# A graph step kernel: layer normalisation on GpSimd and ScalarE, fewer fillers, last tile stored in halves

### What is the reference?

```python
# x [16, 512, 128], adj [512, 512]; 8 Euler steps, dt = 1/8
h0 = maximum(layernorm(x), 0)                  # eps 1e-5, over the last axis
h = h0 @ fc_in_w.T + fc_in_b
alph = sigmoid(alpha)[:, None]
w_eff = w * clip(d, 0, 1) @ w.T
repeat 8 times:
    ax = adj @ h
    f = alph * 0.5 * (ax - h) + h @ w_eff - h + h0
    h = h + dt * f
out = x + h
```

### Which lines change?

The opening fillers go from 25 to 22, and the three groups among the R products from 5, 5 and 8 to 4 each. The copy of R's third and fourth powers moves from VectorE to ScalarE, the high part of the first transposed tile from ScalarE to VectorE. The small chain from statistics to rstd goes to GpSimd, with the reciprocal left on VectorE and the root on ScalarE; batch 1 is normalised on ScalarE in two passes (x minus mean, then times rstd), batch 0 on VectorE. ScalarE copies x0T whole from PSUM first and takes its high part from that copy. The low part of C's even half moves from GpSimd to VectorE. The last tile's addition is made in two halves, by batch: the first is stored from ScalarE's queue, the second from SyncE's.

```diff
 EPS = 1e-5
 GIANT = STEPS // 2

-WARM_UP = 25
-FILL_R = (5, 5, 8)
+WARM_UP = 22
+FILL_R = (4, 4, 4)


 def shell_blocks(t_count):
...
             for b in range(NB):
                 sp.dma_start(xs[:, b], x_rows[b]).then_inc(x_in[b], 16)
             sp.dma_start(b_rows[:], fc_b.partition_broadcast(P)).then_inc(b_in, 16)
-            for t in range(T):
+            for t in range(T - 1):
                 sp.wait_ge(y_set, t + 1)
                 sp.dma_start(out[:, t], y[:, t]).then_inc(stored, 16)
-            sp.wait_ge(stored, 16 * T)
+            sp.wait_ge(y_set, T + 1)
+            sp.dma_start(out[:, T - 1, 1], y[:, T - 1, 1]).then_inc(stored, 16)
+            sp.wait_ge(stored, 16 * (T + 1))

         @block.gpsimd
         def _(pool):
...
                 nc.gpsimd.tensor_tensor(diag_blocks[:, s, :], ident[:], diag[:, s:s + 1].to_broadcast([P, P]),
                                         ALU.mult).then_inc(diag_set, 1)

-            pool.wait_ge(C_hi_set, 1)
-            nc.gpsimd.tensor_tensor(C_lo[:, 0], C[:, 0], C_hi[:, 0].bitcast(F32), ALU.subtract).then_inc(C_even_lo_set, 1)
+            pool.wait_ge(ln_chain, 1)
+            nc.gpsimd.tensor_tensor(halves[:], stats[:, :, 1:3], stats[:, :, 4:6], ALU.add)
+            nc.gpsimd.tensor_tensor(apart[:], stats[:, :, 1], stats[:, :, 4], ALU.subtract).then_inc(ln_chain, 1)
+            pool.wait_ge(ln_chain, 2)
+            nc.gpsimd.tensor_scalar(mean[:], halves[:, :, 0], 0.5, None, ALU.mult)
+            nc.gpsimd.tensor_tensor(apart_sq[:], apart[:], apart[:], ALU.mult).then_inc(ln_chain, 1)
+            pool.wait_ge(ln_chain, 3)
+            nc.gpsimd.tensor_scalar(apart_sq[:], apart_sq[:], D / 4.0, None, ALU.mult)
+            nc.gpsimd.tensor_scalar(minus_mean[:], mean[:], -1.0, None, ALU.mult).then_inc(ln_chain, 1)
+            pool.wait_ge(ln_chain, 4)
+            nc.gpsimd.tensor_tensor(apart_sq[:], apart_sq[:], halves[:, :, 1], ALU.add).then_inc(ln_chain, 1)
+            pool.wait_ge(ln_chain, 5)
+            nc.gpsimd.tensor_scalar(var_eps[:], apart_sq[:], 1.0 / D, EPS, ALU.mult, ALU.add).then_inc(ln_chain, 1)
+            pool.wait_ge(ln_chain, 7)
+            nc.gpsimd.tensor_tensor(newton[:], var_eps[:], rstd0[:], ALU.mult).then_inc(ln_chain, 1)
+            pool.wait_ge(ln_chain, 8)
+            nc.gpsimd.tensor_tensor(newton[:], newton[:], rstd0[:], ALU.mult).then_inc(ln_chain, 1)
+            pool.wait_ge(ln_chain, 9)
+            nc.gpsimd.tensor_scalar(newton[:], newton[:], -0.5, 1.5, ALU.mult, ALU.add).then_inc(ln_chain, 1)
+            pool.wait_ge(ln_chain, 10)
+            nc.gpsimd.tensor_tensor(rstd[:], newton[:], rstd0[:], ALU.mult).then_inc(ln_chain, 1)

             for t in range(T):
                 pool.wait_ge(q_set, NB * (t + 1))
...
                 nc.scalar.activation(LT_hi[:, k, :], ps_st[k % 2][:], ACT.Copy).then_inc(LT_hi_set, 1)

             def x0_high(b):
-                act.wait_ge(normed_set, b + 1)
+                act.wait_ge(normed_sets[b], 1)
                 nc.scalar.activation(x0_hi[:, b], normed[:, b], ACT.Relu).then_inc(x0_hi_set, 1)

             def x0T_high(b):
-                act.wait_ge(x0T_done, b + 1)
-                nc.scalar.activation(x0T_hi[:, b], ps_x0T[b][:], ACT.Relu).then_inc(x0T_hi_set, 1)
+                act.wait_ge(x0T_set, b + 1)
+                nc.scalar.activation(x0T_hi[:, b], x0T[:, b], ACT.Copy).then_inc(x0T_hi_set, 1)

             def l2_high(m):
                 act.wait_ge(L2T_done, m + 1)
...
                 nc.scalar.activation(ZT_hi[:, b], ps_z[b][:], ACT.Copy).then_inc(Z_hi_set, 1)

             def x0T_whole(b):
-                act.wait_ge(x0T_lo_set, b + 1)
+                act.wait_ge(x0T_done, b + 1)
                 nc.scalar.activation(x0T[:, b], ps_x0T[b][:], ACT.Relu).then_inc(x0T_set, 1)

             def first_s_high(b):
...
                 ins.then_inc(G_set, 1)

             l_column(0)
-            lt_high(0)
+            act.wait_ge(R_done, 3)
+            nc.scalar.activation(R[:, 3:5, :], ps_tp[1][:, 0:2 * P], ACT.Copy).then_inc(R_set, 1)
             l_high(0)
             l_column(1)
             l_row(1)
...
             lt_high(2)
             l_high(3)
             g_whole(0)
-            act.wait_ge(ln_chain, 5)
+            act.wait_ge(ln_chain, 6)
             nc.scalar.activation(std[:], var_eps[:], ACT.Sqrt).then_inc(std_set, 1)
+            for t in range(T):
+                nc.scalar.activation(centered[:, t, :], xs[:, 1, t, :], ACT.Identity,
+                                     bias=minus_mean[:, T + t:T + t + 1]).then_inc(centered_set, 1)
             lt_high(3)
+            for t in range(T):
+                act.wait_ge(centered_set, t + 1)
+                if t == 0:
+                    act.wait_ge(ln_chain, 11)
+                ins = nc.scalar.activation(normed[:, 1, t, :], centered[:, t, :], ACT.Copy, scale=rstd[:, T + t:T + t + 1])
+            ins.then_inc(normed1_set, 1)
+            x0T_whole(0)
             x0T_high(0)
+            x0T_whole(1)
+            x0T_high(1)
             x0_high(0)
-            x0T_whole(0)
-            x0T_high(1)
             x0_high(1)
-            x0T_whole(1)
             l2_high(0)
             l2_high(1)
             first_s_high(0)
...
             for s in range(GIANT - 1):
                 for t in range(T):
                     s_high(s, t)
+            act.wait_ge(y_set, T)
+            nc.scalar.dma_start(out[:, T - 1, 0], y[:, T - 1, 0]).then_inc(stored, 16)

         @block.tensor
         def _(pe):
...
                     i = b * T + t
                     ins = nc.vector.tensor_scalar(normed[:, b, t, :], xs[:, b, t, :], mean[:, i:i + 1], rstd[:, i:i + 1],
                                                   ALU.subtract, ALU.mult)
-                ins.then_inc(normed_set, 1)
+                ins.then_inc(normed_sets[b], 1)

             def x0_low(b):
+                dve.wait_ge(normed_sets[b], 1)
                 dve.wait_ge(x0_hi_set, b + 1)
                 relu_lo(x0_lo[:, b], normed[:, b], x0_hi[:, b]).then_inc(x0_lo_set, 1)

             def x0T_low(b):
                 dve.wait_ge(x0T_hi_set, b + 1)
-                relu_lo(x0T_lo[:, b], ps_x0T[b][:], x0T_hi[:, b]).then_inc(x0T_lo_set, 1)
+                lo_part(x0T_lo[:, b], x0T[:, b], x0T_hi[:, b]).then_inc(x0T_lo_set, 1)

             def l2_low(m):
                 dve.wait_ge(L2T_hi_set, m + 1)
...
             powers_of_r(2, 2, 2)
             dve.wait_ge(gate_set, 1)
             make_l(0)
-            powers_of_r(3, 3, 4)
             first_row_of_l()
+            dve.wait_ge(LT_done, 1)
+            nc.vector.tensor_scalar(LT_hi[:, 0, :], ps_st[0][:], 1.0, None, ALU.mult).then_inc(LT_hi_set, 1)
+            lt_low(0)
+            make_l(1)
+            l_low(0)
             dve.wait_ge(dt_ident_set, 1)
             dve.wait_ge(R_set, 2)
             add_c(in_turn(r_terms(0, 2), r_terms(1, 1)))
-            make_l(1)
-            lt_low(0)
-            l_low(0)
             make_l(2)
             statistics(0)
             lt_low(1)
...
             add_c(r_terms(3, 4))
             lt_low(2)
             l_low(2)
-            dve.wait_ge(ln_chain, 1)
-            nc.vector.tensor_tensor(halves[:], stats[:, :, 1:3], stats[:, :, 4:6], ALU.add)
-            nc.vector.tensor_tensor(apart[:], stats[:, :, 1], stats[:, :, 4], ALU.subtract).then_inc(ln_chain, 1)
-            dve.wait_ge(ln_chain, 2)
-            nc.vector.tensor_scalar(mean[:], halves[:, :, 0], 0.5, None, ALU.mult)
-            nc.vector.tensor_tensor(apart_sq[:], apart[:], apart[:], ALU.mult).then_inc(ln_chain, 1)
-            dve.wait_ge(ln_chain, 3)
-            nc.vector.scalar_tensor_tensor(apart_sq[:], apart_sq[:], D / 4.0, halves[:, :, 1], ALU.mult,
-                                           ALU.add).then_inc(ln_chain, 1)
-            dve.wait_ge(ln_chain, 4)
-            nc.vector.tensor_scalar(var_eps[:], apart_sq[:], 1.0 / D, EPS, ALU.mult, ALU.add).then_inc(ln_chain, 1)
             dve.wait_ge(std_set, 1)
             nc.vector.reciprocal(rstd0[:], std[:]).then_inc(ln_chain, 1)
-            dve.wait_ge(ln_chain, 6)
-            nc.vector.tensor_tensor(newton[:], var_eps[:], rstd0[:], ALU.mult).then_inc(ln_chain, 1)
-            dve.wait_ge(ln_chain, 7)
-            nc.vector.scalar_tensor_tensor(newton[:], newton[:], -0.5, rstd0[:], ALU.mult, ALU.mult).then_inc(ln_chain, 1)
-            dve.wait_ge(ln_chain, 8)
-            nc.vector.scalar_tensor_tensor(rstd[:], newton[:], 1.5, rstd0[:], ALU.add, ALU.mult).then_inc(ln_chain, 1)
-            dve.wait_ge(ln_chain, 9)
             lt_low(3)
             l_low(3)
+            dve.wait_ge(ln_chain, 11)
             normalize(0)
-            normalize(1)
             add_fr(0)
             add_fr(1)
             x0T_low(0)
+            x0T_low(1)
             x0_low(0)
-            x0T_low(1)
             x0_low(1)
             add_c(in_turn(r_terms(6, 7), r_terms(4, 7), r_terms(2, 2)))
```

(26 more changed lines are left out.)

### What did one profiled run look like?

The page is one execution under the profiler, slowest core; times in us unless marked ns, Lnnn a source line. Parts: engine busy times, 40 slices in busy tenths (PEclk is TensorE's granted clock), DMA queues, the critical chain, the costliest instruction groups (busy, mean ns, idle before and its releaser), DMA issues.

```text
span 70.9 us, 1138 instructions; the slowest of 8 cores (70.2 to 70.9 us)
## 1 busy us (share of the span) xinstructions
PE 65.7 (93%) x411; PEld 56.4 (80%) x411; DVE 52.6 (74%) x149; ACT 25.6 (36%) x60; POOL 7.1 (10%) x16
## 2 busy tenths in 40 slices
PE   4999999999999869999999999999999999999920
PEld 4987487888648458867999888888899999999910
DVE  1447998997799979999999998697882850870530
ACT  5741779943006385685143001021120620540000
POOL 5180000000000000000070004043040000000000
PEclk9999999999999999999999999999999999999998
DMA  0978940000000000000000000000000000000142
GB/s 1 192 178 250 266 150 0 0 9 0 5 0 0 0 0 5 0 0 0 0 9 0 0 0 0 0 0 0 0 0 0 0 9 0 0 0 0 55 168 73
DMA packets 2021, 2.43 MB, mean 34 GB/s; under 512 B 224, under 2 KB 1504, under 8 KB 2016
## 3 DMA queue, kind: packets, MB, share of 16 engines
q1 hardware_dynamic: 2016, 2.36, 11.9%
HBM read 1.84 MB, written 0.52 MB: 33 GB/s over the span
## 4 chain that ended last, share of the span: by engine, by line
PE 92%; issue 2%; DVE 1%
PE ps_acc L321 11%; PE ps_acc L320 11%; PE ps_acc L319 10%; PE ps_acc L325 5%; PE ps_tp L321 5%; PE ps_tp L319 5%; PE ps_tp L320 5%; PE ps_st L320 4%; PE ps_st L321 4%; PE ps_st L319 4%; PE ps_acc L362 4%; PE ps_acc L370 4%; PE ps_acc L367 4%; PE ps_tp L403 3%; PE ps_tp L330 3%; PE ps_st L354 2%
## 5 line engine op out<-in xcount | busy, mean ns | idle before, releaser
L265 ACT ACTIVATE S_hi<-S 128x256 fp32r<-128x256 f32 x12 | 5.0, 418 | 19.5 <-DVE S L597 19.5
L321 PE MATMUL ps_acc<-S_hi,L2T_lo 128*128 128x256 f32 x32 | 8.9, 280 | 0.0
L320 PE MATMUL ps_acc<-S_lo,L2T_hi 128*128 128x256 f32 x32 | 8.9, 279 | 0.0
L319 PE MATMUL ps_acc<-S_hi,L2T_hi 128*128 128x256 f32 x32 | 8.9, 279 | 0.0
L621 DVE SCALAR_TENSOR_TENSOR C<-R,C 128x128 f32<-128x128 f32 x25 | 7.1, 324 | 0.3
L507 DVE TENSOR_TENSOR S_lo<-S,S_hi 128x256 fp32r<-128x256 f32 (+1 forms) x14 | 7.0, 506 | 0.3 <-ACT S_hi L265 0.3
L320 PEld LDWEIGHTS ps_acc<-S_lo,L2T_hi 128*128 128x128 f32 x32 | 6.0, 188 | 0.0
L319 PEld LDWEIGHTS ps_acc<-S_hi,L2T_hi 128*128 128x128 f32 x32 | 6.0, 187 | 0.0
L321 PEld LDWEIGHTS ps_acc<-S_hi,L2T_lo 128*128 128x128 f32 x32 | 6.0, 188 | 0.0
L325 PE MATMUL ps_acc<-warm 128*128 128x128 bf16 x43 | 4.7, 288 | 1.0 <-DVE warm L639 1.0
L325 PEld LDWEIGHTS ps_acc<-warm 128*128 128x128 bf16 x43 | 4.3, 137 | 1.3 <-DVE warm L639 1.0
(11 more groups left out here) (145 smaller groups left out, 165.2 us busy)
## 6 DMA issues: line engine op xcount, KB each, us to landing
xs<-x_rows SPq DMA_DIRECT2D x2, 256.0 KB, 6.2
out<-y SPq DMA_DIRECT2D x4, 128.0 KB, 2.1
adj_sb<-adj_shell SPq DMA_DIRECT2D x1, 320.0 KB, 5.4
adj_sb<-adj_column SPq DMA_DIRECT2D x1, 256.0 KB, 3.9
adj_sb<-adj_row SPq DMA_DIRECT2D x1, 192.0 KB, 3.9
adj_sb<-adj_shell SPq DMA_DIRECT2D x1, 192.0 KB, 6.2
mats<-matrices SPq DMA_DIRECT2D x1, 128.0 KB, 6.2
cols<-columns SPq DMA_DIRECT2D x1, 67.0 KB, 1.8
```

Of the source, the lines that this page charges most:

```text
L265: nc.scalar.activation(S_hi[(s + 1) % 2][:, t], S[:, t], ACT.Copy).then_inc(S_hi_set, 1)
L319: nc.tensor.matmul(o, a[0], b[0], start=start, stop=False)
L320: nc.tensor.matmul(o, a[0], b[1], start=False, stop=False)
L321: return nc.tensor.matmul(o, a[1], b[0], start=False, stop=stop)
```

### What were the times without the change?

| | before |
|---|---|
| median of 3 runs | 72.69 us |
| profiled execution | 72.65 us |
| span of its slowest core (core 1) | 70.9 us |
| spans of the 8 cores | 70.2 to 70.9 us |
| granted TensorE clock, mean by core | 0.997 to 1.0 |
| TensorE busy | 65.7 us, 93% |
| VectorE busy | 52.6 us, 74% |
| ScalarE busy | 25.6 us, 36% |
| GpSimd busy | 7.1 us, 10% |
| chain that ended last | TensorE 92%, issue 2%, VectorE 1% |

### What was predicted before the run?

TensorE, busy for 93% of the span, was taken to set the end. Fillers at the start 0.5, idle time 1.06 and a shorter way 0.05 summed to 1.6 us, so 72.69 goes to 71.1 us, range 70.6 to 71.7.

### Did it help?

New time over old: 0.9916, so faster.

The changed kernel took 0.9916 of the time before (95% interval 0.9897 to 0.9934), with 72.68 us before over 20 executions: 0.6 us faster, which makes 72.07 us, where 71.1 (70.6 to 71.7) had been forecast. That ratio leaves out eleven of this kernel's 20 executions and none of the 20 of before: ten in which one or two cores were over a microsecond longer than the rest, and one of 78.04 us in which four cores were granted a clock of 0.84 to 0.88. The ten took 72.94 to 73.44 us, more than the kernel before, and the median over all 20 is 72.97 us. So in half of its executions the changed kernel is slower and not faster; why the long cores come about is part of what follows.

A forecast was written before the change was run, and what follows sets the result against it.

The forecast's parts named there:

- waits for x0T: TensorE's idle time in the chain, 0.35 and 0.71 us: both should go once ScalarE copies PSUM at once, gaining 1.06 us.
- pace of the matmuls: TensorE's matmuls behind the start and the waits: the sum held no term for a change of their pace.
- way to the first transposes: Ahead of the first transposes: a shorter way gives up to 0.1 us more, entered in the sum as 0.05.
- the prediction's adverse case: GpSimd's twelve small dependent operations take 0.65 us apiece, transposes of the normalised rows come 1.9 later: 73.5 us; slower 0.04.
- The fillers: Fillers at TensorE's start: 0.34, 0.11 and 0.2 us from three groups, less 0.15 to 0.2 handed back: 0.5 us.
- If that step stays where it is in time: TensorE's clock step-up, read just before the last eight fillers: if its time holds, slower earlier products hand back 0.15 to 0.2 us.
- The last tile in halves: Last store: halves cost about 0.1 us of adding and save at most as much in the transfer: nil.
- C's split back on VectorE: Ahead of q: VectorE takes the split (about 0.65 us), six C terms of 2.53 us shrink; about half a microsecond slack left.

### Why was the prediction wrong?

**The outcome.** The kernel got 0.6 us faster because ScalarE copies x0T whole as soon as TensorE has made it, which brought a later mark of TensorE's work, the second product of b (`make_g`), 1.51 us nearer to the transposes of the normalised rows. It got only 0.6 us faster because 0.68 us of that went to matmuls that start 2 to 3% further apart because their operands lie at shifted SBUF addresses, and 0.35 us to a longer chain ahead of those transposes. The forecast of 1.6 us, to 71.1, had neither loss. That is the step that failed: it summed the fillers and the waits that would go, and took every matmul behind them, and the way ahead of them, as unchanged or a little better. And the 0.6 us hold only for half of the executions; in the other half one or two cores got over a microsecond longer, and the kernel took 72.94 to 73.44 us beside 72.68 before.

**The waits for x0T: right in kind, the term too small.** The prediction took 0.35 and 0.71 us of idle time from the chain, 1.06 in all. Measured were 1.51: the two groups of eight products, 1.13 us each, also closed up into one piece of 1.78 us. With this order alone in the kernel before, and nothing else changed, it took 71.89 us beside 72.96, so this gain needs no relief of VectorE.

**What was missing: the pace of the matmuls.** The prediction let the 37 us from the second product of b to the last add stand as they were; they took 37.92 us and not 37.24. The change put a tensor of 32 bytes and one of 2,048 bytes a partition ahead of the states in SBUF, and from there on matmuls of 256 columns started every 120.0 ns instead of 117.7, those of 512 columns in q every 233.3 instead of 226.8. Allocated last instead, the same two tensors gave 117.7 and 226.8 and 37.24 us for the stretch; and an unused tensor of 32 bytes at that place in the kernel before cost it 0.79% (73.34 us against 72.70). This is the largest thing that the forecast lacked. The Trainium skill, page "SBUF — State Buffer", section "Specifications (TRN2)", gives 16-byte cachelines, with a penalty for each crossing to a new one; a shift of 32 bytes keeps every operand where it was with respect to those, so by that rule the pace would have stayed, and here the measurement decides.

**The way to the first transposes: wrong sign.** "A shorter way to the first transposes gives up to 0.1 more", the prediction said. From the first transposes of L to those of the normalised rows it took 13.86 us on the cores whose clock rose early, and not 13.51. Taking the small chain from VectorE did not shorten it: the eight GpSimd operations up to the variance ran from 13.26 to 15.91, ScalarE then made its four passes of x minus mean (1.18 us) ahead of the last transposed tile, and VectorE's low parts and normalisation waited for that tile. VectorE, relieved of the chain, stood idle for 1.45 us just ahead of them. This is read from the trace; no run had the passes behind the tile. TensorE, which had hardly idled there before, now stood still for 0.27 us. GpSimd's operations were 0.33 us apiece in the first eight and 0.26 in the last four, well under the 0.65 that the prediction's adverse case put on each.

**The fillers: 0.5 us forecast, 0.1 to 0.3 measured, and a second outcome that was not forecast.** That the products ahead of the clock's rise run slower was in the sum; that the rise itself could move was not ("If that step stays where it is in time"). Nor was the step just ahead of the last eight fillers, as the prediction read it: before the change it came anywhere between about 4 and 7 us, by the core. With the change's fillers alone in the kernel before, the executions without a long core took 72.44 us at the median against 72.70, and with the fillers of before put back the changed kernel gained 0.64% and not 0.84%, 0.15 us less. But in 4 of 10 executions of the former one or two cores were 1 to 2 us longer, and in 10 of the changed kernel's 20. On one such core four fillers at 7.09 us still took 0.43 us, 107 ns for 128 columns, which is the level of 1.2 GHz; the four transposes behind them took 0.85 us and not 0.46, and the next two products 1.52 us and not 0.86, until TensorE reached its fast level (2.4 GHz; 56 ns a filler, where it is reached early) between 9 and 10 us. On the six cores of the same execution that were not long, that came at about 7 us or before. In front of it lay the same sequence in both cases: fillers from 1.01 us, then products with four fillers between them. So what decides between the two on a given core was not seen. With the fillers of before put back in the changed kernel, all cores were at the fast level by 7.1 us, and none was over 70.6 us in four executions (72.24 us), nor over 70.1 in four more with the two tensors allocated last as well. The Trainium skill, page "TensorE: Matmul & The Clock Gate", section "Part 1: The HAM clock gate", says that the point of the rise depends on where a free-running window stands when the first matmuls come; by that rule cores that start alike rise at different times, and the traces agree, with first fillers at 1.01 us on all cores and rises from about 4 us to between 9 and 10. The page puts the spread at 500 ns to either side; here the rises lay over about 5 us, and the measurement decides.

**What came as forecast.** The last tile in halves gave nothing: from the last add to the end of the span it was 2.74 us before and 2.69 after, the mean of eight cores. C's split back on VectorE did no harm ahead of q, since VectorE's six multiply-adds into C shrank from 2.53 to 1.54 us once GpSimd no longer worked beside them; with the new order of x0T alone, where GpSimd kept the split and the rest came earlier, TensorE lost 0.4 us at the start of q. The Trainium skill, page "GPSIMD Engine Reference", section "1. Specifications", says that GpSimd shares its SBUF interfaces with VectorE and contends with its instructions of two SBUF inputs; these multiply-adds have two, and the trace agrees, 2.53 against 1.54 us.

The terms, as forecast and as measured (us, gains negative):

| term | forecast | measured |
|---|---|---|
| start, fillers | -0.5 | -0.13 (the rest of -0.61) |
| way to the normalised transposes | -0.05 | +0.35 |
| waits for x0T | -1.06 | -1.51 |
| pace of the matmuls | 0 | +0.68 |
| last store | 0 | 0 |
| sum | -1.6 | -0.61 |

With the fillers of before and the two tensors allocated last, the changed kernel took 71.62 us beside 72.96, a gain of 1.3 us: most of the 1.6 that was forecast, though it has none of the 0.5 that the fillers were to give.

### What carries over to other kernels?

When a kernel is bound by TensorE, compare the start-to-start time of equal matmuls before and after a change, ahead of any hunt for waits; a new small tensor in the middle of the list of allocations can shift the operands behind it, so add it at the end, and measure the pace again. Fillers that look idle in one core's chain may hold the clock's rise for another core: look at the rise on every core, over several executions, before taking them out. And look at the order of an engine's work before moving work to idle engines: here the order alone was worth 1.07 us, and all the moves together some 0.3.

### What did the runs show of the hardware?

- The pace of matmuls depends on SBUF addresses: 117.7 against 120.0 ns (256 columns) and 226.8 against 233.3 ns (512 columns) for a shift of 32 or 2,080 bytes a partition. In q only the stationary operands (x0T, Z) had moved, in the steps only the moving one (S), and both slowed. Z's own products ran at 233 ns in both kernels, though their stationary operand (x0) had moved. Which boundary counts, and by what mechanism, was not tried.
- The granted clock of the windows stood at 1.00 between 6 and 8 us on cores 1 and 2 of the changed kernel alike, while fillers took 107 ns on the first and 56 on the second: in these traces the level of the first 10 us is read from durations.
- Fewer fillers, 12 in place of 18 among the products and 22 in place of 25 before them, lengthened 15 of the 152 core spans (all over 70.95 us) of the 19 executions that no other disturbance touched; the two of them in the traced execution had the late rise. Which of the four groups matters was not taken apart. With the old fillers one execution of the kernel before, of the 40 timed in all (74.62 us), had a core of 72.8 us too; there is no trace of it, so whether the clock was its cause stays open.
